# Score matmuls as four 32-row tiles in four banks, and a front end with five raw-weight slots, shared splits and filler matmuls

## What was changed

The raw pieces get five slots instead of three, the two new ones in buffers that stage c uses later. VectorE does three of the subtractions that GpSimd did, and GpSimd's wait for named points of VectorE's work. The third batch's `ctx` and `x` are loaded between the weight pieces. `keep_up` issues matmuls whose results nobody reads, at the start and between the waits of steps 0 and 1. The context transform of batch 1 and the first normalisation of batch 1 are issued earlier. The scores become sixteen matmuls of 32 rows and 128 columns, neighbours on different rows and in different banks (0 to 3), in one group; the four maxima follow one another; the last batch's scores keep banks 2 and 3, one row group at a time. The weight transposes of stage a move behind the probabilities' transposes.

```diff
-        piece = [probs_all[:, 2 * n:2 * n + 2, :].rearrange("p n d -> p (n d)") for n in range(3)]
+        piece = [probs_all[:, 2 * n:2 * n + 2, :] for n in range(3)] + [x2_and_x2n[:], q_and_va]
+        piece = [slot.rearrange("p n d -> p (n d)") for slot in piece]
+        SLOTS = len(piece)
...
-            flat = piece[n % 3][:, 0:int(np.prod(shape[1:]))]
+            flat = piece[n % SLOTS][:, 0:int(np.prod(shape[1:]))]
             return flat if len(shape) == 2 else flat.rearrange("p (k n) -> p k n", k=shape[1])
+        score_bank = lambda r, s: bank[r] if s < NB - 1 else bank[2 + r % 2]
...
-                if n >= 3:
-                    sp.wait_ge(*s_lo.upto(n - 3))
-                sp.dma_start(raw_piece(n), all_pieces[n][2]).then_inc(s_raw[n % 3].sem, 16)
+                if n >= SLOTS:
+                    sp.wait_ge(*s_lo.upto(n - SLOTS))
+                sp.dma_start(raw_piece(n), all_pieces[n][2]).then_inc(s_raw[n % SLOTS].sem, 16)
...
-            for n in range(3, NPIECES):
-                load_piece(n)
-            sp.dma_start(ctxT[:], ctx_t[0]).then_inc(s_ct.sem, 16)
-            for dst, src in ((wkv, wkv_in), (wq, wq_in), (wqk, wqk_in)):
-                sp.dma_start(dst[:], src).then_inc(s_wc.sem, 16)
-            sp.dma_start(idx[:], perm).then_inc(s_idx.sem, 16)
...
+            def load_inputs(s):
                 sp.wait_ge(*a_kv.upto(s - 1))
                 sp.dma_start(ctx_in[:], ctx_v[s]).then_inc(s_c.sem, 16)
                 sp.wait_ge(*a_x1.upto(s - 2))
                 sp.wait_ge(*s_x.upto(s - 1))
                 sp.dma_start(x_in[s % 2], x[s]).then_inc(s_x.sem, 16)
+            for n in range(3, 13):
+                load_piece(n)
+            load_inputs(2)
+            for dst, src in ((wkv, wkv_in), (wq, wq_in), (wqk, wqk_in)):
+                sp.dma_start(dst[:], src).then_inc(s_wc.sem, 16)
+            sp.dma_start(idx[:], perm).then_inc(s_idx.sem, 16)
+            for n in range(13, NPIECES):
+                load_piece(n)
+            sp.wait_ge(*s_lo.upto(14))
+            sp.dma_start(ctxT, ctx_t[0]).then_inc(s_ct.sem, 16)
...
+            for s in range(2, NB):
+                if s > 2:
+                    load_inputs(s)
...
             def step(t, par, a, b, c):
-                fill = t if t < 2 else None
-                if a:
-                    inverse_root(0, a_ln, a_rstd, t)
-                if fill == 0:
-                    pool.wait_ge(*a_rstd.upto(t))
-                    split(*range(0, 7))
-                if fill == 1:
-                    split(*range(7, NPIECES))
-                if a:
+                if t == 0:
+                    inverse_root(0, a_ln, a_rstd, 0)
+                    pool.wait_ge(*a_mx.upto(0))
+                    split(2)
+                    pool.wait_ge(*s_lo.upto(3))
+                    split(4, 5, 6)
+                    inverse_root(1, b_ln, b_rstd, 0)
+                    inverse_root(0, a_ln, a_rstd, 1)
+                elif a:
+                    if t > 1:
+                        inverse_root(0, a_ln, a_rstd, t)
+                    else:
+                        pool.wait_ge(*a_xn.upto(1))
+                        split(7, 8)
+                        pool.wait_ge(*b_sel.upto(0, 1))
+                        split(9)
+                        pool.wait_ge(*a_nmx.upto(1))
+                        split(10, 11)
+                        pool.wait_ge(*b_sel.upto(0, 3))
+                        split(*range(12, NPIECES))
                     inverse_root(1, b_ln, b_rstd, t)
...
-                    e = act.activation(pr[:, k % 2, r, :], bank[2 + k % 2][:, r * P:(r + 1) * P], ACT.Exp,
-                                       bias=nsmax[:, k, r:r + 1], accum_out=sums[:, k, r:r + 1])
+                    e = act.activation(pr[:, k % 2, r, :], score_bank(k, s)[:, r * P:(r + 1) * P], ACT.Exp,
+                                       bias=nsmax[:, r, k:k + 1], accum_out=sums[:, r, k:k + 1])
...
                 for n in ns:
-                    act.wait_ge(*s_raw[n % 3].upto(n // 3))
+                    act.wait_ge(*s_raw[n % SLOTS].upto(n // SLOTS))
...
+                if t == 1:
+                    split(9, 10)
+                if t == 0:
+                    split(0, 1)
                 if c:
...
-                if fill == 0:
-                    split(*range(0, 1))
-                if fill == 0:
-                    split(*range(1, 2))
...
-                if fill == 0:
-                    split(*range(2, 3))
+                if t == 1:
+                    split(11)
...
+                if t == 0:
+                    split(2)
...
-                if fill == 0:
-                    split(*range(3, 5))
-                if fill == 0:
-                    split(*range(5, 6))
-                if fill == 1:
-                    split(*range(9, 10))
+                if t == 1:
+                    split(12, 13)
+                if t == 0:
+                    split(3, 4, 5)
...
-                if fill == 1:
-                    split(*range(10, 11))
...
-                if fill == 1:
-                    split(*range(11, 12))
...
-                if fill == 1:
-                    split(*range(12, 13))
+                if t == 1:
+                    split(14, 15)
...
+                if t == 1:
+                    split(16)
+                if t == 0:
+                    split(6, 7, 8)
                 if c:
                     probs_T(2, sc)
-                if fill == 0:
-                    split(*range(6, 9))
...
-                if fill == 1:
-                    split(*range(13, 16))
...
-                if fill == 1:
-                    split(*range(16, 17))
...
+            def keep_up(n, src):
+                for _ in range(n):
+                    pe.matmul(bank[3][:, 0:src.shape[1]], src[:, 0:P], src[:], start=True, stop=True)
...
+                    pe.wait_ge(s_desc.sem, 16)
+                    keep_up(2, desc)
+                    for stage, n in ((a_corr, 3), (a_mx, 4), (a_cut8, 3), (a_nine, 4), (a_cut9, 3), (a_e9, 3), (a_z, 3)):
+                        pe.wait_ge(*stage.upto(s))
+                        keep_up(n, desc)
                 pe.wait_ge(*a_w.upto(s))
+                if s >= 2:
+                    pe.wait_ge(*c_pT.upto(s - 2, 1))
                 turn(bank[0], e1.rearrange("p c t -> p (c t)"), CT, a_wTp)
             def weight_coefficients(s):
                 pe.wait_ge(*a_wT.upto(s))
+                if s >= 2:
+                    pe.wait_ge(*c_pT.upto(s - 2, 2))
...
-            def scores(k, s):
+            def scores(s):
                 pe.wait_ge(*c_qT.upto(s))
-                if k == 0:
+                pe.wait_ge(*c_keys.upto(s))
+                pe.wait_ge(*c_v.upto(s))
+                if s + 2 < NB:
+                    pe.wait_ge(*a_xc.upto(s + 2))
+                    pe.wait_ge(*a_corr.upto(s + 2))
+                else:
+                    pe.wait_ge(*a_x1.upto(NB - 1))
+                for k in range(HG):
+                    for r in range(RG):
+                        rows = slice(LKV * r, LKV * (r + 1))
+                        m = pe.matmul(bank[r][:, k * P:(k + 1) * P], qT[rows, k, :], ckv[rows, :],
+                                      start=True, stop=True)
+                m.then_inc(c_s.sem, 1)
+            def last_scores(r):
+                s = NB - 1
+                if r == 0:
+                    pe.wait_ge(*c_qT.upto(s))
                     pe.wait_ge(*c_keys.upto(s))
                     pe.wait_ge(*c_v.upto(s))
-                if k >= 2:
-                    pe.wait_ge(*c_pT.upto(s, k - 1))
-                pe.matmul(bank[2 + k % 2][:], qT[:, k, :], ckv[:].rearrange("p r t -> p (r t)"), start=True, stop=True)\
-                    .then_inc(c_s.sem, 1)
+                if r >= 2:
+                    pe.wait_ge(*c_pT.upto(s, r - 1))
+                rows = slice(LKV * r, LKV * (r + 1))
+                for k in range(HG):
+                    m = pe.matmul(bank[2 + r % 2][:, k * P:(k + 1) * P], qT[rows, k, :], ckv[rows, :],
+                                  start=True, stop=True)
+                m.then_inc(c_s.sem, 1)
...
-                                      prT[:, k, r * P:(r + 1) * P], start=True, stop=True)
+                                      prT[:, r, k * P:(k + 1) * P], start=True, stop=True)
...
+                if t == 1:
+                    context_coefficients(sa)
+                    keep_up(2, desc)
+                    pe.wait_ge(*b_ln.upto(sb_))
+                    keep_up(4, desc)
                 if b:
                     ffn_T(sb_)
-                if a:
+                if a and t != 1:
                     context_coefficients(sa)
...
-                    scores(0, sc)
+                    scores(sc)
                 if b:
                     gate_2(2, sb_)
-                if c:
-                    scores(1, sc)
                 if b:
                     ffn_out(0, sb_)
                     hidden(2, sb_)
```

(138 more changed lines are left out.)

2 lines of the change are left out of this document (removed).

## What the kernel has to compute

```python
x = x + tanh(g_xattn[0]) * autocorrelation(layernorm(x), ctx, ctx)   # FFT correlation, top 9 delays, softmax, mix
x = x + tanh(g_ffn[0])   * ffn0(layernorm(x))      # argmax of each block of 32 gates masks w1 (512 x 1792), then w2
x = x + tanh(g_xattn[1]) * attention(layernorm(x), ctx)              # below
x = x + tanh(g_ffn[1])   * ffn1(layernorm(x))      # permuted, 16 heads, up, gelu, down

def attention(Q, K):
    C_q, C_kv = Q @ Wq_d, K @ Wkv_d                # 64 and 32 latents
    CqWqk = (C_q @ W_qk).reshape(b, n, 16, 32)
    scores = einsum('bnhl,bkl->bhnk', CqWqk, C_kv) / sqrt(32)
    out = einsum('bhnk,bkhd->bnhd', softmax(scores), (C_kv @ Wv_u).reshape(b, nkv, 16, 32))
```

## Baseline

| | |
|---|---|
| median of 3 runs | 451.19 us (450.89 to 451.62) |
| the profiled execution, its own time | 452.21 us |
| its span in the trace | 450.4 us |
| granted TensorE clock, mean | 0.968 |
| TensorE matmul busy | 400.4 us, 89% |
| VectorE busy | 330.3 us, 73% |
| ScalarE busy | 214.5 us, 48% |
| GpSimd busy | 81.1 us, 18% |
| DMA | 28.62 MB, mean 64 GB/s |

### One profiled run, no edit

How to read it: one execution, slowest core, us unless ns; L and a number is a source line. 1 busy time by engine, 2 the same in 40 slices (tenths; PEclk the granted TensorE clock), 3 DMA queues, 4 the chain that set the end, 5 groups by cost and what they waited for, 6 DMA issues and landing times.

```text
span 450.4 us, 6854 instructions
## 1 busy us (share of the span) xinstructions
PE 400.4 (89%) x2404; PEld 279.6 (62%) x2404; DVE 330.3 (73%) x725; ACT 214.5 (48%) x589; POOL 81.1 (18%) x102
## 2 busy tenths in 40 slices
PE   4175978999999999999999999999999899989872
PEld 1123755677668766876687768766776677754441
DVE  3743998699769986998699869986998595545511
ACT  5542442364436443644364536552755235477432
POOL 1855088200020002000200020002000130000153
PEclk9676998999999999999999999999999999999997
DMA  8552046000110021002100210021000471010241
GB/s 297 167 182 59 36 132 189 2 1 1 70 48 1 1 72 47 1 0 72 47 1 0 71 47 2 1 71 47 1 1 25 140 279 32 30 36 36 83 164 47
DMA packets 19105, 28.62 MB, mean 64 GB/s; under 512 B 1664, under 2 KB 10880, under 8 KB 19072
## 3 DMA queue, kind: packets, MB, share of 16 engines
q1 hardware_dynamic: 9552, 17.50, 12.0%
q0 software_dynamic: 1552, 6.42, 4.1%
q10 hardware_dynamic: 7968, 4.26, 3.4%
HBM read 22.02 MB, written 6.29 MB: 63 GB/s over the span
## 4 chain that ended last, share of the span: by engine, by line
PE 72%; DVE 14%; ACT 5%; issue 4%; POOL 3%; DMA 1%; ACTq 0%; DVEq 0%; POOLq 0%
PE bank L774 16%; PE bank L794 12%; PE bank L693 9%; PE bank L831 6%; PE bank L741 6%; PE bank L736 3%; PE bank L709 3%; PE bank L723 3%; PE bank L874 2%; PE bank L844 2%; POOL rstd L413 2%; PE bank L890 2%; PE bank L755 2%; PE bank L764 2%; PE bank L714 1%
## 5 line engine op out<-in xcount | busy, mean ns | idle before, releaser
L411 POOL TENSOR_TENSOR vare<-mv,eps 128x1 f32<-128x1 f32 x32 | 6.1, 189 | 312.5 <-DVE mv L1053 312.5
L560 ACT ACTIVATE probs_all<-bank,nsmax 128x128 f32<-128x128 f32 x128 | 45.1, 378 | 33.8 <-DVE nsmax L1169 33.8
L523 ACT ACTIVATE hT_hi<-bank 128x512 fp32r<-128x512 f32 (+1 forms) x32 | 17.3, 542 | 75.8 <-PE bank L693 75.8
L794 PE MATMUL bank<-w_hi,hT_hi 128*128 128x512 f32 x112 | 40.9, 481 | 1.3 <-ACT hT_hi L523 0.6
L425 POOL TENSOR_TENSOR w_lo<-probs_all,w_hi 128x1024 fp32r<-128x1024 f32 x14 | 34.3, 2447 | 16.7 <-ACT w_hi L595 16.1
L794 PE MATMUL bank<-w_hi,hT_lo 128*128 128x512 f32 x112 | 32.4, 405 | 3.7 <-DVE hT_lo L1208 2.9
L774 PE MATMUL bank<-w_hi,x1T_hi 128*128 128x512 f32 (+1 forms) x128 | 34.1, 388 | 0.4 <-DVE x1T_lo L1201 0.3
L831 PE MATMUL bank<-ckv,qT 128*128 128x512 f32 x64 | 31.5, 594 | 0.7 <-ACT qT L550 0.7
L794 PE MATMUL bank<-w_lo,hT_hi 128*128 128x512 f32 x112 | 31.3, 395 | 0.0
L774 PE MATMUL bank<-w_hi,x1T_lo 128*128 128x512 f32 (+1 forms) x128 | 31.3, 366 | 0.0
L774 PE MATMUL bank<-w_lo,x1T_hi 128*128 128x512 f32 (+1 forms) x128 | 31.2, 366 | 0.0
(11 more groups left out here) (150 smaller groups left out, 871.1 us busy)
## 6 DMA issues: line engine op xcount, KB each, us to landing
probs_all<-in_w SPq DMA_DIRECT2D x14, 512.0 KB, 4.0
scratch<-probs_all ACTq DMA_DIRECT2D x14, 256.0 KB, 2.3
ctx_in<-in_ctx SPq DMA_DIRECT2D x8, 256.0 KB, 3.3
x_and_x<-in_x SPq DMA_DIRECT2D x8, 256.0 KB, 3.5
qT<-in_ctx_t SPq DMA_DIRECT2D x8, 256.0 KB, 2.6
probs_all<-in_c2r SPq DMA_DIRECT2D x2, 448.0 KB, 7.1
scratch<-probs_all SPq DMA_DIRECT2D x2, 256.0 KB, 2.8
inv<-in_inv SPq DMA_DIRECT2D x1, 384.0 KB, 5.5
```

What stands on the lines that cost most here:

```text
L523: act.activation(hT_hi[:, 0:n], bank[4][:, 0:n], ACT.Copy).then_inc(b_hT.sem, 1)
L560: e = act.activation(pr[:, k % 2, r, :], bank[2 + k % 2][:, r * P:(r + 1) * P], ACT.Exp, bias=nsmax[:, k, r:r + 1], accum_out=sums[:, k, r ...
L794: m = pe.matmul(bank[7][:], x[:, k * P:(k + 1) * P], w[:, k0 // P + k, :], start=q == 0 and j == 0, stop=q == nq - 1 and j == len(passes) - 1)
```

## Timing with the edit

New time over old: 0.968, so faster.

| | before | after |
|---|---|---|
| median | 451.04 us (450.48 to 451.62, 4 runs) | 436.09 us (433.98 to 439.55, 4 runs) |
| ratio to before | | 0.968, 95% interval 0.9645 to 0.9715 |
| the profiled execution: time, span | 452.21, 450.4 us | 436.85, 435.0 us |
| TensorE matmul busy | 400.4 us | 393.0 us |
| VectorE busy | 330.3 us | 325.5 us |

The change is faster by 14 to 15 us, inside the range and 5 us short of the likeliest case. The slices of the page after (10.9 us each) show the start: the thin stretch of the TensorE row has filled up and the clock row has lost its low values there.

A forecast was written before the change was run, and what follows sets the result against it. TensorE was taken to bound the steady steps (busy 50.34 of 51.00 us), a chain of VectorE work, waits and slow TensorE work the front end. 451.2 - 14 - 6 = 431.2 us, said as 431; range 424 to 440 us.

The forecast's parts named there:

- the likeliest case: Whole kernel: 451.2 us less 14 for the steady steps and 6 for the start-up gives 431.2, said as 431 us.
- What the score matmuls cost: Steady step on TensorE: four 128-row matmuls of 3.44 us become sixteen 32-row ones of 1.05 us, running together.
- What a steady step gives: Seven steps: 2.4 us saved in each (16.8), less 0.4 a step for VectorE dependence and shared banks; 14 us remain.
- The feared waits for the shared banks: Slower case (chance 0.03): banks shared with the first stage cost 0.7 us in seven steps, part of reaching 456 us.
- The front end: Start-up chain of VectorE work, waits and slow TensorE work: about 7 us to gain, of which 6 are kept.
- The context transform of batch 1 off the chain: Start-up, ahead of gate_1: the second context transform, 3.41 us on the chain, moves to before the wait.
- GpSimd beside VectorE: Start-up: holding back and sharing GpSimd's subtractions, beside which one VectorE operation takes 2.75 us, may give 1.5 us.
- Raw slots: Start-up: no gain booked; weights may arrive late, and in the 456 us slower case (chance 0.03) eat the gain there.
- The clock: Start-up: a higher granted clock in the transposes and products around the context transform should give about 2 us.
- The last step: Last batch's scores, issued one row group at a time, were said to save nothing.

## Review

### Why the prediction held in its range and missed in its terms

The main cause of the measured gain is the front end. Alone it takes the kernel to 440.2 us, ratio 0.977; the score part alone to 445.3 us, ratio 0.991. The prediction had it the other way round: 14 us from the steady steps and 6 from the front end. By the two traces the seven steps with the new scores gave 5.8 us, 8 less than forecast, the two steps of the front end 11.4, 5 more, and the last step lost 1.8, where the forecast had no change. So 20 us became 15. That the measured time lies inside the range is in part luck: with 6 us from the front end and all else as measured, it would have been some 441.5 us, outside it.

**What the score matmuls cost.** Right. It took 3.44 us for four 128-row matmuls and put 1.05 for sixteen of 32 rows on different row groups and banks, by two other tiled groups of the kernel; the trace has 1.10. This is 3.1 times less time for the same number of columns. The Trainium skill (TensorEngine Tiling (Array Packing), Overview) gives up to 4 times for a small dimension of 32. This trace has 3.1.

**What a steady step gives.** This is the step that failed. The prediction took 2.4 us off TensorE, put 0.4 back for VectorE, and booked 2.0 a step. Measured are 0.79 (45.37 to 44.58 us). It granted that VectorE's idle time is partly dependence, but priced that at 0.4 us. It also read 7.7 idle us in a step, where that was a window of 51 us; a step of 45.37 us has 7.2. That idle time lies outside one long stretch. There (211.2 to 234.9 us in the trace after) VectorE works without a gap to speak of, up to the low part of the hidden values of chunk 1, which TensorE needs. TensorE's busy time fell by 1.9 us a step: 0.8 of it showed, and 1.1 became a wait ahead of the gate product of chunk 3, for VectorE. Two runs tell this from its rivals. With two of the four maxima moved behind a mask, that wait vanished and stood again at the low part of hidden chunk 1; the step stayed at 44.58 us. With each maximum reading 32 of 128 keys, 1.6 us less VectorE work, the step fell to 43.70 us and the kernel to 429.4 us (ratio 0.951), with the same banks and the same TensorE work. The feared waits for the shared banks are not among TensorE's waits in the traced steady step. The Trainium skill (TensorEngine Tiling (Array Packing), PSUM Bottleneck) says that with TensorE four times faster the copies out of PSUM may become the bottleneck. The trace agrees in part: the four maxima, 0.68 us each, are such reads and lie in the stretch that holds the step, but so do operations on SBUF alone.

**The front end.** The mechanisms were named rightly and sized too small: 7 us, of which 6 kept, against 11.4 by the milestones and 2.3% (10 us) with the front end alone. The milestones give somewhat too much: with only the scores changed step 1 was 2.3 us shorter too, and at least 1.3 of it was a higher granted clock in that trace than in the one before.

- *The context transform of batch 1 off the chain.* The prediction had 3.4 us. Put back, with the six fillers beside it taken out, step 1 is 2.4 us longer; the kernel's time (439.0 us) could not be told from that of the change.
- *GpSimd beside VectorE.* The prediction had 1.5 us. In batch 0 three VectorE operations on the chain (the negated maxima, the weights' product, their division) took 0.94, 2.75 and 1.80 us before, each beside a GpSimd subtraction, and take 0.17, 0.69 and 0.69: 3.9 us less. Without GpSimd's waits for named points of VectorE's work, step 1 is 4.8 us longer (43.91 against 39.07) and the kernel takes 440.6 us; 3.0 of the 4.8 are VectorE operations beside GpSimd, and 1.5 are products of the first hidden chunk, which ran in part at a granted clock of 0.50. In the kernel before, one wait of 13.6 us for a high part let seven subtractions fall into VectorE's mask work: its `key` took 1.14 us there, and takes 0.43 undisturbed. The waits don't keep the two apart everywhere: in step 1 of the change one product still took 2.10 us beside GpSimd. The Trainium skill (GPSIMD Engine Reference, Specifications) says that GpSimd's way into SBUF is shared with VectorE, and contended where a VectorE instruction has two SBUF inputs or runs in a two-port mode. The traces agree for two SBUF inputs, with 2.53 against 0.43 us, and an unchanged 0.69 beside GpSimd for an operation that takes one input from PSUM. The normalisation, with one large SBUF input, stretched as well, from 0.53 to 2.57 us; in which mode it ran no trace here shows.
- *Raw slots.* The prediction gave them no gain, and named late weights only as a danger. With three slots in the new order ScalarE waits 6.8 us for one raw piece, step 1 is 6.5 us longer and the kernel takes 441.8 us. This is the term that it lacked. What five slots would give in the old order, no run shows.
- *The clock.* The prediction had about 2 us. The fillers (matmuls whose results nobody reads) keep the granted clock at 1.00 between 15 and 30 us; without them it is 0.50 (1.2 of 2.4 GHz) from 20 to 25 us and 0.77 and 0.70 around that, and batch 0's first residual comes 2.7 us later. They don't hold it everywhere: from 10 to 15 us it was 0.66 in the change's trace and 1.00 in that of the kernel with two maxima moved back. Without any filler the kernel takes 436.7 us (ratio 0.9689), which can't be told from the change (436.1, 0.968), but is above the kernel with two maxima moved back (434.2, 0.9636), whose steady step is the same. So some 2 us at the end are likely and not shown by a clean pair.

These parts do not add up to 11.4 us, as each was undone with the others in place; undoing one can lay open a wait that another hides.

**The last step.** The prediction had no change. It is 1.8 us longer in the profiled execution. The later scores, now one row group at a time, cost 0.25 us of it. The rest is the clock: the last products up and down took 1.09 and 1.10 us before, and 1.85 and 1.97 after. The chains of both, before and after:

```profile
440.59 1.09 PE bank L874 x8
...
442.93 1.10 PE bank L890 x16
```

```profile
423.61 1.85 PE bank L931 x8
...
426.71 1.97 PE bank L947 x16
```

The granted clock was 1.00 up to 444.4 us before; after, it was 0.69 from 423 to 425 us and 0.50 from there. What sets when the clock falls there stays open. It fell 10 to 11 us ahead of the end in the change, in the scores alone, with the two maxima moved back, without GpSimd's waits and with the late context transform, but 4 to 5 us ahead of it in the kernel before, with the front end alone, without fillers, with narrow maxima and with three slots. Kernels with the new scores are on both sides, so the scores alone do not set it. One trace of each doesn't tell a cause from chance. The four runs of the change had mean granted clocks of 0.994, 0.990, 0.983 and 0.979 and, in that order, spans of 432.2, 433.5, 435.0 and 437.8 us; the trace is of the third. So the clock differs between runs of one kernel, and goes with 5.6 us of its time.

### What to carry to other kernels

Where an engine is 99% busy, shortening its work pays only down to the next unbroken stretch of work elsewhere. Look for the stretch in which a second engine has no gap and see what hangs on its end, rather than at that engine's idle time over the whole step; moving work inside such a stretch changes nothing, making one piece smaller does. In a start-up phase, buffers for raw data, the order of work and what two engines do at the same time can each be worth several microseconds, and they must be tried with each other in place. A single trace there also holds the luck of the clock: with the same work ahead of it, the first milestone came at 27.3 to 28.6 us in five kernels.

### What the runs showed of the hardware that was not expected

- Beside a GpSimd subtraction of 2.4 us, a VectorE operation of 128 x 512 with both inputs in SBUF takes 1.1 to 2.5 us instead of 0.43 (`key`, bf16), and 1.2 to 2.8 or 1.8 instead of 0.69 (the weights' product and their division, f32). A normalisation with one large SBUF input and scalars took 2.57 instead of 0.53. An operation with one of its two inputs from PSUM keeps 0.69, and in the kernel before the sum over the weights (a reduction with one SBUF input, at 59.98 us, amid three subtractions) kept 0.70.
- A granted clock of 1.00 instead of 0.50 to 0.77 between 15 and 30 us was worth 2.7 us at the first milestone. At the end it was 436.09 us with the fillers and 436.74 without, a difference inside the spread of the runs with them (434.0 to 439.6).
- A maximum over 128 x 512 from PSUM takes 0.68 us, over 128 x 128 0.28 us.
